# W2 products of one tile alternated with W1 products of the next, in the half-tile part of a mixture-of-experts kernel

**Profiler page.** How to read it: one execution, slowest core, us unless ns; L and a number is a source line. 1 busy time by engine, 2 the same in 40 slices (tenths; PEclk the granted TensorE clock), 3 DMA queues, 4 the chain that set the end, 5 groups by cost and what they waited for, 6 DMA issues and landing times.

```text
span 1607.6 us, 49968 instructions
## 1 busy us (share of the span) xinstructions
PE 1502.6 (93%) x14415; PEld 1316.5 (82%) x14415; DVE 1065.8 (66%) x3738; ACT 979.2 (61%) x2188; POOL 848.4 (53%) x796
## 2 busy tenths in 40 slices
PE   2239999999999999999999999999999999999995
PEld 1128888888888888888888888888888888888885
DVE  6886777676666776777766767767777666543332
ACT  4546666666666666666666666666666666554442
POOL 2544665555556566555555665665555555532222
PEclk9999999999999999999999999999999999999998
DMA  8735565565566566665655765655556555642222
GB/s 319 258 96 109 110 118 106 105 114 105 105 115 120 108 116 107 111 107 109 111 99 112 117 114 112 121 103 111 105 111 106 105 104 98 109 54 43 42 39 25
DMA packets 335464, 175.97 MB, mean 109 GB/s; under 512 B 248496, under 2 KB 324848, under 8 KB 335088
## 3 DMA queue, kind: packets, MB, share of 16 engines
q1 hardware_dynamic: 274560, 86.75, 28.4%
q0 software_dynamic: 50160, 69.24, 24.3%
q10 hardware_dynamic: 10496, 16.78, 3.0%
HBM read 35.93 MB, written 87.60 MB: 77 GB/s over the span
## 4 chain that ended last, share of the span: by engine, by line
PE 91%; DVE 4%; DMA 2%; issue 1%; ACT 1%; ACTq 0%; POOLq 0%; DVEq 0%; SPq 0%
PE ps L973 43%; PE psy L1089 43%; PE psa L973 2%; DVE w_bytes L615 1%; PE psl L973 1%; DMA out<-res,tok 1%; DMA xin<-in_x 1%; DMA w_bytes<-in_L_ffn_W 0%; ACT xta L539 0%; PE psy L1057 0%; PE pss L1019 0%; DVE amax L957 0%; PE pss L1014 0%; ACT rec L523 0%; PE pss L991 0%
## 5 line engine op out<-in xcount | busy, mean ns | idle before, releaser
L973 PE MATMUL ps<-xt,w_bytes 128*128 128x256 f16 (+1 forms) x6816 | 737.3, 265 | 3.6 <-ACT h L573 3.1
L472 POOL DMA_INDIRECT out<-res,tok x263 | 426.3, 1621 | 572.6 <-DVE res L916 461.4
L1089 PE MATMUL psy<-w_bytes,hidden 128*128 x6312 | 710.6, 273 | 1.2 <-DVE res L905 1.1
L973 PEld LDWEIGHTS ps<-xt,w_bytes 128*128 x6816 | 638.5, 98 | 83.2 <-issue 6.6
L1089 PEld LDWEIGHTS psy<-w_bytes,hidden 128*128 128x128 f16 x6312 | 614.9, 98 | 75.8 <-issue 1.8
L932 DVE SCALAR_TENSOR_TENSOR hidden<-h,hidden 128x512 f16<-128x512 f32 x528 | 341.7, 688 | 410.7 <-ACT hidden L586 409.7
L573 ACT ACTIVATE h<-ps,b_col 128x256 f32<-128x256 f32 (+1 forms) x1136 | 431.6, 458 | 214.8 <-PE ps L973 151.7
L449 POOL DMA_INDIRECT records<-rec,dest x256 | 268.1, 1047 | 113.4 <-issue 76.1
L586 ACT ACTIVATE hidden<-h 128x512 f16<-128x512 f32 x528 | 306.3, 641 | 0.0
L441 POOL TENSOR_SCALAR var_eps<-mv 128x1 f32<-128x1 f32 x128 | 122.2, 955 | 55.8 <-DVE mv L626 55.6
L543 ACT ACTIVATE shift<-amax,gb_col 128x1 f32<-128x1 f32 x128 | 37.6, 293 | 187.3 <-DVE amax L957 187.3
(11 more groups left out here) (134 smaller groups left out, 714.4 us busy)
## 6 DMA issues: line engine op xcount, KB each, us to landing
xin<-in_x SPq DMA_DIRECT2D x64, 256.0 KB, 3.5
out<-xin SPq DMA_DIRECT2D x128, 128.0 KB, 2.7
w_bytes<-in_L_ffn_W ACTq DMA_DIRECT2D x14, 1024.0 KB, 8.3
out<-res,tok POOLq DMA_INDIRECT x263
records<-rec,dest POOLq DMA_INDIRECT x256
xt<-records SPq DMA_TRANSPOSE x142, 4.0
hidden<-in_L_ffn_W ACTq DMA_DIRECT2D x2, 1024.0 KB, 7.1
meta<-records SPq DMA_DIRECT2D x121, 9.0 KB, 3.4
```

Source lines behind the costliest of these rows:

```text
L472: pool.indirect_dma_start(out=out, out_offset=bass.IndirectOffsetOnAxis(ap=tok[:, st.slot(off, 8), h:h + 1], axis=0), in_=res[:, slot, h, ...
L973: ins = pe.matmul(psum, a, b, start=n == 0, stop=n == len(parts) - 1)
L1089: ins = pe.matmul(psy[:, h, :], hidden[:, slot, k, c * SLOTS + h * P:c * SLOTS + (h + 1) * P], mats[h % len(mats)][kw], start=c == 0 and n ...
```

**Old kernel.**

| what | value |
|---|---|
| profiled execution | 1609.35 us, span 1607.6 us |
| TensorE matmul busy | 1502.6 us, 93% of the span |
| VectorE, ScalarE, GpSimd busy | 66%, 61%, 53% |
| share of the chain that ended last | PE 91% |
| granted clock, 1460 to 1580 us | 1.00 |
| busy in 1500 to 1540 us | PE 39.85, PEld 34.47, ACT 19.89, DVE 13.21, POOL 9.25 us |
| 48 W2 products of a whole tile (at 1444.49 us) | 5.24 us |
| the chain behind 1579.8 us | VectorE's read, then four adds of 3.60 to 3.71 us with the work between them |

**Computes.**

```python
x = x + gnn(layernorm(x), adj, adj, b)          # 128 graphs of 128 nodes
xf = layernorm(x).reshape(-1, 256)
probs = softmax(xf @ Wr + br); topk_p, topk_i = top_k(probs, 2)
# tokens gathered by expert into expert_in [E, cap, 256], cap = 1.25 * N * K / E
h = gelu(einsum('ecd,edf->ecf', expert_in, W1) + b1)      # 256 -> 1024
expert_out = einsum('ecf,efd->ecd', h, W2) + b2           # 1024 -> 256
y = zeros.at[tok].add(expert_out[slot] * w_norm)
x = x + y
```

**Change tried.** For tiles 121 to 131 a step now makes one stream: one W2 product of the preceding tile, then two W1 products (one, in the last tile with a single half). The W2 sums of these tiles go in turn to `psa` (the bank of the graph layer, which is done by then) and `psy`. TensorE waits for VectorE's read of the sums of two tiles back. The terms of a W1 sum come in another order for all tiles, and the register expressions of the weight blocks are written once per term.

```diff
+        def y_bank(tile):
+            return psa[:].rearrange("p (h d) -> p h d", h=2) if tile >= WHOLE - 1 and (tile - WHOLE) % 2 else psy
...
-                        ins = dve.scalar_tensor_tensor(res[:, slot, h:h + n], psy[:, h:h + n], 1 / (HS * WS),
+                        ins = dve.scalar_tensor_tensor(res[:, slot, h:h + n], y_bank(st.t - off)[:, h:h + n], 1 / (HS * WS),
...
+            def up_products(tile, c):
+                slot = tile % 4
+                for h, cols in parts_of(tile):
+                    order = ((0, 0, 0), (0, 0, 1), (0, 1, 0), (1, 1, 0), (1, 0, 0), (1, 0, 1))
+                    parts = [(w_block(experts[tile][h], kw, dc * DFF + c * P, P), xt[:, slot, 2 * kx + dc, cols])
+                             for dc, kw, kx in order]
+                    out_cols = ps1[c // 2][:, c % 2 * SLOTS + cols.start:c % 2 * SLOTS + cols.stop]
+                    for n, (w, a) in enumerate(parts):
+                        yield pe.matmul(out_cols, w, a, start=n == 0, stop=n == len(parts) - 1)
...
+            def down_products(tile, c):
+                halves = halves_of(tile)
+                mats = [[w_block(e, 2 + k, c * D, D)
+                         for k in range(2)] for e in experts[tile]]
+                for n, (k, kw) in enumerate(((0, 0), (1, 0), (0, 1))):
+                    for h in range(halves):
+                        yield pe.matmul(y_bank(tile)[:, h, :],
...
+            def up_and_down(st, off):
+                tile = st.t - off
+                pe.wait_ge(xt_in[st.slot(off, 4)], landed(tile))
+                if tile == WHOLE:
+                    pe.wait_ge(amax_done, GRAPHS)
+                pe.wait_ge(y_read, st.val(off, plus=-2))
+                for c in range(FC):
+                    wait_up(st, off, c)
+                    wait_down(st, off + 1, c)
+                    ups = up_products(tile, c)
+                    for down in down_products(tile - 1, c):
+                        for up in itertools.islice(ups, len(parts_of(tile))):
+                            last_up = up
+                    assert next(ups, None) is None
+                    last_up.then_inc(h_psum, 1)
+                down.then_inc(y_psum, 1)
...
-                if st.at(off, NF):
+                if st.at(off, WHOLE):
...
+                if st.at(off + WHOLE, NF - WHOLE):
+                    up_and_down(st, off)
...
-                if st.at(off, NF):
+                if st.at(off, WHOLE - 1) or st.at(off + NF - 1, 1):
```

More of the change, by code:

```diff
@@ L25 @@
+import itertools
 from contextlib import ExitStack
@@ new lines, in down_products @@
+            def down_products(tile, c):
[5 more added lines that the diff above has]
+                        yield pe.matmul(y_bank(tile)[:, h, :],
+                                        hidden[:, tile % 2, k, c * SLOTS + h * P:c * SLOTS + (h + 1) * P],
+                                        mats[h % len(mats)][kw],
+                                        start=c == 0 and n == 0 and h == 0, stop=c == FC - 1 and n == 2 and h == halves - 1)
@@ new lines, in wait_up, with wait_down @@
+            def wait_up(st, off, c):
+                if c % 2 == 0 and st.later(off, 1):
+                    pe.wait_ge(gelu_done, st.val(off, 1, FC, c + 2 - FC))
+            def wait_down(st, off, c):
+                if c % 2 == 0:
+                    pe.wait_ge(h_done, st.val(off, 1, FC // 2, c // 2 + 1))
+            def up_and_down(st, off):
[14 more added lines that the diff above has]
+                down.then_inc(y_psum, 1)
@@ L1026, in body @@
                     experts[st.t - LAG] = load_experts(pe, st.t - LAG)
-                e_up, e_down = (experts.get(st.t - off) for off in (LAG, LAG + 1))
                 off = LAG
-                if st.at(off, NF):
-                    slot = st.slot(off, 4)
+                if st.at(off, WHOLE):
                     if st.t == off:
                         pe.wait_ge(w_lo, 2 * E)
-                    pe.wait_ge(xt_in[slot], landed(st.t - off))
+                    pe.wait_ge(xt_in[st.slot(off, 4)], landed(st.t - off))
                     for c in range(FC):
[L1036 to L1045, removed]
+                        wait_up(st, off, c)
+                        for ins in up_products(st.t - off, c):
+                            pass
                         ins.then_inc(h_psum, 1)
+                if st.at(off + WHOLE, NF - WHOLE):
+                    up_and_down(st, off)
                 routing(st)
@@ L1074, in body @@
                 off = LAG + 1
-                if st.at(off, NF):
-                    slot = st.slot(off, 2)
+                if st.at(off, WHOLE - 1) or st.at(off + NF - 1, 1):
                     if st.t == off:
                         pe.wait_ge(w_lo, 4 * E)
-                    if st.later(off, 1):
+                    if st.later(off + NF - 1, 0):
+                        pe.wait_ge(y_read, st.val(off, plus=-1))
+                    elif st.later(off, 1):
                         pe.wait_ge(y_read, st.val(off))
                     for c in range(FC):
[L1082 to L1092, removed]
+                        wait_down(st, off, c)
+                        for ins in down_products(st.t - off, c):
+                            pass
                     ins.then_inc(y_psum, 1)
```

**Estimate beforehand.** The prediction took TensorE's instruction stream to bound the half-tile part: 1609 - 15 (ten mixed steps) + 3.5 (later read at the end), about 1598 us, range 1588 to 1611 us.

**Effect.** Change in run time: +0.3%.

The changed kernel takes 1614.06 us (median of 9 runs, 1613.65 to 1614.32) against 1609.15 us (9 runs, 1608.47 to 1610.06): 1.003 times the time of before, 95% interval 1.002 to 1.004. It is slower by 0.3%, and outside the predicted range. The profiled execution has a span of 1612.2 us; before it was 1607.6 us.

The account below looks back on a forecast made before the run.

Parts of the forecast that it names:

- the half-tile part: Steps with half tiles: bound by TensorE's instruction stream, one step 13.12 us, 5.40 us W2 products and 7.72 us W1 products.
- the time of the columns: Step in the half-tile part if columns alone counted: 55 ns per 128-column product, 10.5 us a step.
- the spare feed behind each long product: Mixed steps: spare 30 ns behind each W2 product serves short W1 products; 11.6 us a step, 15 us less over ten.
- The tail: End of the run: VectorE takes the last hidden rows first, so the read of W2's sums starts 3.5 us later.
- The strongest way to the other side: Mixed steps: loads wait for the preceding product's start, triples cost as before, tail adds 3.5 us: 1612.5 us; slower: 0.15.

**Why the prediction was wrong.**

The prediction was 1598 us, faster; 1614.06 us was measured. Two things decided it. The ten steps with two half tiles, in which the products now alternate (the mixed steps), gained nothing: they took 130.08 us, and 130.05 us before. Their length is set by the instructions in TensorE's queue, and alternating takes none away. And the tail, the time behind the last W2 product of tile 129, grew by 5.1 us. That tail is the measured loss.

**That the half-tile part is bound by TensorE's instruction stream: right.** With constant weight addresses, so without any register operation in its queue, a step fell from 13.39 to 10.60 us and the kernel to 1590.41 us. The prediction had put the time of the columns at 10.5 us. The Trainium skill, in "TensorE: Matmul & The Clock Gate", section "Back-to-back issue gap", gives about 81 ns for a sustained product of 128 columns with its weight load; the 75 to 80 ns of the W1 products before the change look like it, but at constant addresses the same products ran at about 55 ns, so here the measurement decides: 80 ns was not a limit of the pair of instructions.

**That the spare feed behind each long product could be given to short ones, 11.6 us a step: wrong, and this is the step that failed.** The time was not spare: the kernel before already used it to run ahead. There TensorE's queue was 1.7 us ahead at the end of the W2 group: it had issued all of it and began the register loads at 1473.3 while products ran until 1474.96. The queue works without a pause through the whole step, so the step is the sum of its instructions: 144 weight loads and 144 products, 94 register operations, two loads from memory, some semaphore waits. Reordering changes only which of the two groups TensorE waits in, and 0 of that sum. The prediction took a register operation at the 32 ns of its record, 21 ns a product; in these steps they follow one another 112 ns apart. By an estimate from that, 94 of them are 10.5 us and the two loads 1.28 us of the 13.10. With the loads replaced by register moves a step took 12.17 us in the old order and 12.46 us in the mixed one, 0.93 us less in both. The Trainium skill, in "Advanced Engine Details and Errata", section "Sequencer Loop", has engine instructions pushed into a queue of their own, while a control instruction is executed by the sequencer; the trace of before agrees, with 1.7 us of queued products running beside the loads, and the 0.93 us show that this moves the cost rather than removes it.

**What the change added to that sum, which the prediction left out:** merging the two loops leaves five semaphore waits a step that are instructions of their own, instead of two. Taking four of them out, because the wait for the hidden rows implies them, gave 13.01 us instead of 13.39. That is about 0.095 us each, and three of them make the 0.29 us by which the steady mixed step is longer than 13.10 us.

**Why the steps still came out even:** the first mixed step, whose W2 products belong to a whole tile, ran at 10.49 us instead of 12.66, with nearly as many register operations (76 and 78). Here the prediction's mechanism did work in part. A whole tile's W2 products need few register operations, and in the kernel before the queue had got 2.1 us ahead of them and then only kept their pace; in the mixed order that time served W1 products. The rest is a lead used up: counted from the start of the register loads to the end of the last product's record, it fell in this step from 2.1 to 1.1 us, while it stayed at 2.1 us in the kernel before. By an estimate from that, about 1.2 us of the 2.2 were gained by the order and 1.0 us borrowed. The eight steady steps, 0.29 us longer each, took back the 2.3 us that the first two had won.

**The tail: mechanism right, size too small.** The prediction said that VectorE would take the last hidden rows before the W2 sums, since both now come at the end of the step, and put 3.5 us on it. VectorE was done with the hidden rows at 1582.55, 3.5 us after the last product had begun. The read of tile 129's sums came 4.5 us later than before, counted from its last product (4.95 against 0.49 us): the copies and the register loads, which VectorE does between the two, took another 1.45 us and were left out of the sum. The adds behind it were 0.6 us slower, for a reason that stays open. The same delay sits at tiles 128 and 130 and is hidden behind the first: with only tile 129 read before the hidden rows the tail fell from 33.19 to 31.62 us, with 129 and 130 read so to 30.13 us, against 28.10 before the change. The 2 us that are left stand behind the adds of tile 128, which is still read late.

**The strongest way to the other side** had nearly the right time, 1612.5 us, partly by luck. It had the mixed step no shorter than the old one, which held for the ten steps together, but by the wrong mechanism: weight loads held back to one product ahead. The 10.60 us step at constant addresses, with the same loads and products in the same order, rules that out. Its tail was the same 3.5 us, 1.6 us too little.

With both corrections in one kernel (four waits fewer a step, the reads of tiles 129 and 130 early) the mixed order took 1607.84 us against 1609.82 us: the ratio is 0.9988, interval 0.9979 to 0.9998. The ten steps took 126.51 us there against 130.05 us, and the tail gave 2.0 us of that back. No run put the fewer waits into the old order, so how much of the gain is the alternation alone was not separated.

**What to carry to other kernels.**

Before counting on one group's spare feed to help another, add up the engine's queue over the whole repeating step: if register operations, loads and waits already fill it without a pause, order buys nothing and only fewer instructions do. Order can win back only time in which the queue is as far ahead as it gets and waits for its products, as in the first mixed step. When loops are merged, look at how many semaphores meet on one instruction and drop those that another wait implies. Ask who consumes both results: two results that come at the same moment queue up at their reader, and it matters most where a serial tail follows.

**What the runs showed of the hardware.**

- A register operation in TensorE's queue costs more than its record of 32 ns: where the queue set the pace, such operations followed one another 112 ns apart, with one pair of weight load and product between them or with two. Without register operations and loads from memory the step was 2.8 us shorter (10.60 instead of 13.39 us), 0.93 of it what the two loads cost over moves.
- Two loads of a number from SBUF into a TensorE register take 1.28 us of its queue with the operations behind them (296 to 309 ns are the load itself), and 0.93 us of it came back when they were made register moves, in either order of the products.
- A semaphore wait that stands in TensorE's queue as an instruction of its own cost about 0.095 us in this stream (0.38 us for four).
- TensorE's queue was 2.1 us ahead at the end of a whole tile's W2 products, both times (register loads from 1447.6 and 1460.3, the products before them ended at 1449.7 and 1462.4).
- The profile's busy time of TensorE does not tell a starved engine from one at its peak: 39.10 of 39.25 us busy, where 31.8 us would do at the rate of the 10.60 us step (three of them).
